# Half of a chunk's node-score loads moved from SyncE to ScalarE, and the zeros of the partial sums to the end of the load queue

### Which function is being tuned?

```python
def _L0_gnn_ref(x, src, dst, W, attn_l, attn_r, bias, Wo, bo, gamma, beta):
    h = (x @ W).reshape(-1, H, F)                  # H = 4 heads of F = 32
    el = (h * attn_l).sum(-1)
    er = (h * attn_r).sum(-1)
    e = jax.nn.leaky_relu(el[src] + er[dst], 0.2)
    emax = jax.ops.segment_max(e, dst, num_segments=N)
    ee = jnp.exp(e - emax[dst])
    denom = jax.ops.segment_sum(ee, dst, num_segments=N)
    alpha = ee / denom[dst]
    msg = h[src] * alpha[:, :, None]
    rst = jax.ops.segment_sum(msg, dst, num_segments=N)
...
# second layer: sums over edges, added up in DRAM by the kernel
    deg = jax.ops.segment_sum(ew, row, num_segments=num_nodes)
    h_j = ew[:, None] * h[col]
    aggr_out = jax.ops.segment_sum(h_j, row, num_segments=num_nodes)
```

### What was edited?

SyncE issues the `er` loads of the first 16 tiles of a chunk. ScalarE issues the other 16 in a new function `fetch`, for chunk n + 1 at the head of its step n, after the same wait for `s_batch`. The eight stores of zeros go from ScalarE's start to SyncE's end, behind its last load, and SyncE waits there until they have landed.

```diff
 # SyncE
-                        for q in range(pieces):
-                            for k in range(q * PIECE, (q + 1) * PIECE):
-                                if k % U == 0:
-                                    firsts = windows(sp, n * B0 + k)
-                                sp.dma_start(er[:, r, k, :], table0[bass.ds(firsts[k % U], P), C + H:C + 2 * H]).then_inc(s_erw[r], 16)
+                        for k in range(B0 // 2):
+                            if k % U == 0:
+                                firsts = windows(sp, n * B0 + k)
+                            sp.dma_start(er[:, r, k, :], table0[bass.ds(firsts[k % U], P), C + H:C + 2 * H]).then_inc(s_erw[r], 16)
...
+                    sp.wait_ge(s_zero, 1)
+                    for k in range(COPIES):
+                        sp.dma_start(sums1[k].rearrange("(t p) c -> p t c", p=P), zero[:, :].unsqueeze(1).to_broadcast([P, NPAD // P, W1])).then_inc(s_clear, 16)
+                    sp.wait_ge(s_clear, 16 * COPIES)
...
 # ScalarE
-                    act.wait_ge(s_zero, 1)
-                    for k in range(COPIES):
-                        act.dma_start(sums1[k].rearrange("(t p) c -> p t c", p=P), zero[:, :].unsqueeze(1).to_broadcast([P, NPAD // P, W1])).then_inc(s_clear, 16)
                     act.wait_ge(s_ready, 1)
 
+                    def fetch(n, r):
+
+                        act.wait_ge(s_batch, n + 1)
+                        for k in range(B0 // 2, B0):
+                            if k % U == 0:
+                                firsts = windows(act, n * B0 + k)
+                            act.dma_start(er[:, r, k, :], table0[bass.ds(firsts[k % U], P), C + H:C + 2 * H]).then_inc(s_erw[r], 16)
+
                     def step(n, g, r):
+                        if not (isinstance(n, int) and n == last):
+                            fetch(n + 1, (r + 1) % R)
                         for q in range(pieces):
...
-                    peeled_ring(act, BATCHES, R, step)
-                    act.wait_ge(s_clear, 16 * COPIES)
+                    fetch(0, 0)
+                    peeled_ring(act, last, R, step)
+                    step(last, last // R, last % R)
```

### What does the profiler show before the change?

How to read it: one execution, slowest core, us unless ns; L and a number is a source line. 1 busy time by engine, 2 the same in 40 slices (tenths; PEclk the granted TensorE clock), 3 DMA queues, 4 the chain that set the end, 5 groups by cost and what they waited for, 6 DMA issues and landing times. The chain is left out here.

```text
span 13657.8 us, 155094 instructions
## 1 busy us (share of the span) xinstructions
PE 6762.3 (50%) x32248; PEld 5831.0 (43%) x32248; DVE 6432.9 (47%) x16464; ACT 1557.3 (11%) x2288; POOL 7661.3 (56%) x6452
## 2 busy tenths in 40 slices
PE   0244444444444555555555267777777733433332
PEld 0244433444433444444444246666666623333332
DVE  2244433344444555555555656666666532323324
ACT  1011111111110111111111011111111100000000
POOL 0344444444423888888888435555555436666664
PEclk9555555555555555555555577888787855555555
DMA  4722222222213666666666511111111111111111
GB/s 82 137 70 69 69 70 70 69 67 69 70 49 58 95 95 94 94 95 95 95 95 95 115 45 39 38 40 39 38 40 38 33 36 43 44 43 43 43 43 47
DMA packets 1237669, 890.43 MB, mean 65 GB/s; under 512 B 510182, under 2 KB 1070957, under 8 KB 1236788
## 3 DMA queue, kind: packets, MB, share of 16 engines
q0 software_dynamic: 386880, 430.42, 17.5%
q1 hardware_dynamic: 791892, 417.35, 12.6%
q10 hardware_dynamic: 58624, 39.79, 1.9%
HBM read 723.87 MB, written 162.93 MB: 65 GB/s over the span
## 5 line engine op out<-in xcount | busy, mean ns | idle before, releaser
L1007 POOL DMA_INDIRECT sums<-sumrows,index x1612 | 2872.0, 1782 | 843.0 <-issue 373.2
L552 POOL DMA_INDIRECT rows<-table,index x1612 | 1652.8, 1025 | 2307.1 <-DMA index<-in_src_batches 1831.0
L1130 POOL DMA_INDIRECT rows<-table,index x1612 | 1567.4, 972 | 1629.7 <-DMA index<-in_src_groups 1111.9
L1380 POOL DMA_INDIRECT rows<-table,index x1612 | 1568.8, 973 | 1086.6 <-DMA index<-in_src_groups 619.7
L1416 PE MATMUL psS<-hot,rows 128*128 128x128 f32 x3224 | 958.3, 464 | 1528.8 <-DMA rows<-table,index 564.7
L1416 PEld LDWEIGHTS psS<-hot,rows 128*128 128x128 f32 x3224 | 769.0, 318 | 1718.1 <-issue 866.0
L984 PE MATMUL psX<-same,hotW 128*128 128x128 f32 x3224 | 836.3, 441 | 1308.0 <-DVE hotW L923 1308.0
L692 DVE TENSOR_TENSOR ACC<-ACC,psA 128x128 f32 x1612 | 464.2, 288 | 1971.0 <-remote 941.9
L984 PEld LDWEIGHTS psX<-same,hotW 128*128 128x128 f32 x3224 | 717.9, 328 | 1428.2 <-DVE hotW L923 1428.2
L1255 PEld LDWEIGHTS psS<-hot,mid 128*128 128x128 f32 x6448 | 1030.5, 235 | 209.4 <-issue 152.8
L1403 DVE TENSOR_TENSOR ACC<-ACC,psS 128x128 f32 x1612 | 465.1, 289 | 1378.7 <-issue 895.9
(11 more groups left out here) (257 smaller groups left out, 10105.0 us busy)
## 6 DMA issues: line engine op xcount, KB each, us to landing
relB<-rel_f SPq DMA_DIRECT2D x204, 512.0 KB
win<-table SPq DMA_DIRECT2D x1612, 64.5 KB
srow<-src_f SPq DMA_DIRECT2D x403, 256.0 KB
rows<-table,index POOLq DMA_INDIRECT x4836
er<-table SPq DMA_DIRECT2D x1632, 2.0 KB
sums<-zero ACTq DMA_DIRECT2D x8, 3225.0 KB
sums<-sumrows,index POOLq DMA_INDIRECT x1612, 3.3
part<-sums SPq DMA_DIRECT2D x7, 3160.5 KB, 15.3
```

The lines of the kernel that those rows point to most:

```text
L552: nc.gpsimd.indirect_dma_start(out=rows[:, r, k, :], out_offset=None, in_=table0[:, :], in_offset=bass.IndirectOffsetOnAxis(ap=index[:, r, ...
L1007: nc.gpsimd.indirect_dma_start(out=sums1[s * U + u][:, :], in_=sums[:, s, u, :], in_offset=None, compute_op=ALU.add, out_offset=bass.Indir ...
L1130: nc.gpsimd.indirect_dma_start(out=rows[:, r, u, :], out_offset=None, in_=table2[:, :], in_offset=bass.IndirectOffsetOnAxis(ap=index[:, r, ...
L1380: nc.gpsimd.indirect_dma_start(out=rows[:, r, u, :], out_offset=None, in_=table3[:, :], in_offset=bass.IndirectOffsetOnAxis(ap=index[:, r, ...
```

### What were the times without the change?

| | us |
|---|---|
| median of 3 runs (13648.32 to 13679.16) | 13669.83 |
| the profiled execution | 13659.64 |
| its span | 13657.8 |
| VectorE busy | 6432.9 |
| TensorE matmul busy | 6762.3 |
| GpSimd busy | 7661.3 |
| ScalarE busy | 1557.3 |

### Faster or slower?

Change in run time: +4.2%.

The changed kernel took 14,240.45 us (median of 8 runs, 14,202.12 to 14,266.49), the kernel before 13,670.79 us in the same comparison: a ratio of 1.0415, 95% interval 1.0399 to 1.0430. It is slower by about 570 us.

What follows compares the result with a forecast made beforehand. The prediction saw no engine at its limit and took VectorE's waits before its adds in the edge stage as the cost: 13,670 - 360 (chunks) - 40 (zeros) = 13,270 us, 8 times in 10 between 13,060 and 14,150.

Steps and rivals of the forecast that it cites:

- the reading of VectorE's waits: First layer's edge stage: the gather, SyncE's loads and VectorE's adds together cause the 20 us of waits in an ordinary chunk.
- if the jam goes: First layer's edge stage: without those waits a chunk takes 62 us, 7.7 us less; 360 us less over 47 chunks.
- The price of ScalarE's loads: Edge stage, ahead of the next chunk's one-hots: 16 loads on ScalarE add 12.3 us to each chunk's path.
- The rival: Edge stage: the gather alone slows it, a chunk takes about 82 us, kernel 14,210 us; slower by over 0.2%: chance 0.38.
- The zeros: Edge stage's start and end: first chunk some 110 us earlier, about 70 us given back behind the last load.

### Why was the prediction wrong?

**The main cause.** The change puts 16 loads on ScalarE ahead of the one-hots that the scores of a chunk are computed from, and the scores then fall into a stretch in which GpSimd's gather slows all engines: they start 51.7 us into a chunk (median) and not 17.6 us, and a chunk takes 81.9 us and not 70.2. With the loads alone moved, and the zeros left, the kernel took 4.14% longer than the kernel before; the whole change 4.15%. With the whole change but the same 16 loads issued behind the one-hots, it was 1.1%.

**The step that failed** is the reading of VectorE's waits. An ordinary chunk takes 20 us longer than the next-to-last one, beside which only 12 tiles are gathered; VectorE waits before its adds (39.5 us in all, against 20.1 there), and SyncE issues slowly in the same stretch. "I read this as one jam, made by the gather, SyncE's loads and VectorE's adds together" put the blame on all three, so that halving SyncE's loads would end it: "if the jam goes", a chunk saves those 20 us. The gather makes the jam by itself, and it did not go. The reading came from SyncE crawling in the same stretch as VectorE, 46.18 us for 32 loads; but SyncE was slowed by the jam too. With one load from a fixed address in place of SyncE's 32, a chunk still took 66.7 us; with all 32 kept and 12 gathers instead of 32, it took 49.7 us (one execution of each). In a kernel with nothing but gathers and copies at fixed addresses, 16 copies took 22.4 us beside the gather and 1.85 us after it. SyncE's loads did end early after the change, 9.64 us for its 16, and the jam stayed.

**The price of ScalarE's loads** was about right: 12.3 us forecast on the path, 9.23 us measured for the issue of the 16, and 59.6 against 49.6 us for the next-to-last chunk. That it is about as large in the full chunks, 11.7 us, has another reason than a sum of times: the jam ends about 49 us into a chunk either way, and what counts is the work left then. Before, 20.2 us were left (median); after, with the score only at 51.7 us, 33.7 us.

**The rival** named in the prediction, that the gather alone makes the jam and a chunk takes 82 us, is what happened: 81.9 us and 14,240 us against its 14,210. That the totals are so close is partly luck: it counts 40 us won by the zeros, where 51.5 us were won at the stage's start and 58.8 lost at its end, and the rest of the kernel, which the change does not touch, was 24 us shorter in the profiled execution. The rival needed more weight: the gather was the only thing known to be short in the fast chunk that the estimate used, while all 32 of SyncE's loads were in it. That one row already spoke against SyncE's loads as the cause.

**The zeros**, moved from ScalarE's start to SyncE's end: the prediction counted 110 us won at the start and 70 lost at the end. The first weighting came 51.5 us earlier, not 110: the first chunk then runs beside its own gathers and slows too, ScalarE waiting 17.9 and 29.2 us before its third and fourth one-hot pieces. The end lost 58.8 us. With the zeros alone moved the kernel took 0.28% longer.

The Trainium skill, in "DMA: Bandwidth & Descriptors", section "Issuing engines are not separate DMA queues", says that starting DMAs on several engines saves only the issuing engine's time. The trace agrees: SyncE's issue fell from 46.18 us for 32 loads to 9.64 us for 16, ScalarE was held for 9.23 us by the others, and the chunk became no shorter.

### What carries over to other kernels?

Work moved to an idle engine has to be placed in that engine's order: an engine busy 11% of the time can still stand on the path at the moment that counts. When two things are slow in the same stretch, look for the stretch of the trace in which only one of the suspects is missing before calling either the cause. Here a long run of indirect gathers slowed the four engines that issued beside it, and what set the time of a chunk was the work left when the run ended: 20.2 us before, 33.7 us after.

### What did the runs show of the hardware?

While GpSimd issues indirect gathers back to back (one in 1.25 us) VectorE, ScalarE, TensorE and SyncE all issue slowly. In a kernel of gathers and small copies the first call is at 30.37 and the first slowed copy at 37.45, six gathers later; the last calls are at 149.32 and 611.74, and VectorE is back at full pace at 164.35 and 624.98, 13 to 15 us later. In the changed kernel it was sooner: last call at 2685.89, VectorE's adds again from 2690.85. The instructions last as long as ever (0.18 us for a copy, 0.29 us for an add). What holds the issue back is not settled. The DMA engines were busy for only 0.20 of that stretch in the kernel of copies, so their throughput is not what was short, and from 75 to 140 us no packet of code was loaded, so it is not that either.

The Trainium skill, in "Runtime: NRT & Kernel Launch", section "Instruction fetch mechanics", says that a taken branch to a page not held makes the engine wait for its code. Every sixth chunk of the kernel before, where the loop turns, takes 74.3 us instead of 69.5, which agrees; no run shows that the code is what it waits for there. The slow copies beside the gather are another matter: written out, with no branch, and looped, 16 of them took the same 22.4 us.
